# Expert weights of a gated two-layer stack: two large loads split into eight, issued one by one and later

## The diff under test

SyncE no longer issues the two loads at once behind the others. It waits until TensorE has finished `a_av.1:0`, then loads `w1` in four pieces of two experts (256 KB) and `w2` in four more; each piece is issued only when the one before it has landed. The two places that read the weights wait for all four pieces of their tensor. Work on the engines is unchanged.

```diff
+PARTS = 4
...
-                sp.dma_start(w1_s[:], w1).then_inc(ld_w1, 16)
-                sp.dma_start(w2_s[:], w2).then_inc(ld_w2, 16)
+                after(sp, "TensorE", "a_av", 0, 1)
+                for part, (dst, source, landed) in enumerate(((w1_s, w1, ld_w1), (w2_s, w2, ld_w2))):
+                    if part:
+                        sp.wait_ge(ld_w1, 16 * PARTS)
+                    for n in range(PARTS):
+                        if n:
+                            sp.wait_ge(landed, 16 * n)
+                        experts = slice(n * E // PARTS, (n + 1) * E // PARTS)
+                        sp.dma_start(dst[:, experts], source[:, experts]).then_inc(landed, 16)
                 for stage, k, g in steps_of("SyncE"):
...
-                        pe.wait_ge(ld_w1, 16)
+                        pe.wait_ge(ld_w1, 16 * PARTS)
...
-                        pe.wait_ge(ld_w2, 16)
+                        pe.wait_ge(ld_w2, 16 * PARTS)
```

## What the kernel has to compute

```python
x = x + tanh(g_xattn[0]) * _L0_xattn_ref(_layernorm(x), ctx, ctx, ...)      # 16 heads, squared scores
x = x + tanh(g_ffn[0])   * _L0_ffn_ref(_layernorm(x), w_gate, w_up, w_down)  # fp4 quantise, silu(gate) * up, down
x = x + tanh(g_xattn[1]) * _L1_xattn_ref(_layernorm(x), ctx, ctx, mask, ...) # one head, softmax
x = x + tanh(g_ffn[1])   * _L1_ffn_ref(_layernorm(x), ...)
...
def _moe(x, gW, gb, W1, b1, W2, b2):             # inside _L1_ffn_ref, after its attention; d = 128, f = 256, E = 8
    gates = softmax(xf @ gW + gb)
    top2_scores, top2_idx = top_k(gates, 2)
    w = (one_hot(top2_idx, E) * top2_scores[..., None]).sum(1)
    h = relu(einsum('nd,edf->enf', xf, W1) + b1[:, None, :])
    y = einsum('enf,efd->end', h, W2) + b2[:, None, :]
    return einsum('ne,end->nd', w, y)
```

## The kernel as it stood

| what | value |
|---|---|
| time, median of 3 runs (lowest to highest) | 125.44 us (123.7 to 125.57) |
| the profiled execution's own time | 124.83 us |
| span of its slowest core (core 2), from first to last instruction | 123.1 us |
| spans of the cores 0 to 7 | 121.4, 121.4, 123.1, 121.4, 122.1, 121.2, 121.9, 120.3 us |
| busy on core 2 | TensorE 87%, VectorE 65%, ScalarE 50%, GpSimd 29% |
| stop of TensorE inside `a_av.1:0`, put down to "issue", on cores 0, 2, 4, 7 | 1.89, 2.73, 2.16, 1.62 us; goes on at 20.83, 22.51, 21.49, 21.33 us |
| the same place on core 5 | no stop; granted clock 0.74 in 10 to 15 us, 0.50 in 15 to 20 us |
| granted clock on core 2 in 15 to 20, 20 to 25, 25 to 30, 30 to 35 us | 1.00, 0.88, 0.77, 1.00 |
| the same on core 0 | 1.00, 0.66, 1.00, 1.00 |
| DMA on core 2 in 10 to 15, 15 to 20, 20 to 25 us | 313, 240, 26 GB/s |
| issue of `w1` and of `w2` by SyncE | 9.35 and 9.74 us |
| first matmuls that read the expert weights (`xmT,w_s`) | 79.13 us |

### One profiled run, no edit

The page is one execution under the profiler, slowest core; times in us unless marked ns, Lnnn a source line. Parts: engine busy times, 40 slices in busy tenths (PEclk is TensorE's granted clock), DMA queues, the critical chain, the costliest instruction groups (busy, mean ns, idle before and its releaser), DMA issues.

```text
span 123.1 us, 2984 instructions; the slowest of 8 cores (120.3 to 123.1 us)
## 1 busy us (share of the span) xinstructions
PE 107.0 (87%) x1116; PEld 83.5 (68%) x1116; DVE 80.2 (65%) x266; ACT 61.3 (50%) x155; POOL 36.0 (29%) x55
## 2 busy tenths in 40 slices
PE   6988883699898987898877998899999999999940
PEld 4566652588676774575555766759998989989830
DVE  0314997158699987979999177499533747176582
ACT  1329093276837573643827923647593436325500
POOL 5200399957500075322405035300000200002312
PEclk9999999859999999999999999999999999999999
DMA  3989993000000000000000000000000000000011
GB/s 96 188 252 277 300 275 120 24 0 3 3 5 0 5 0 0 0 0 0 8 0 0 0 8 0 0 0 5 0 0 5 0 0 0 0 3 5 3 43 43
DMA packets 3551, 5.14 MB, mean 42 GB/s; under 512 B 1096, under 2 KB 2896, under 8 KB 3280
## 3 DMA queue, kind: packets, MB, share of 16 engines
q1 hardware_dynamic: 2832, 4.42, 12.5%
q10 hardware_dynamic: 704, 0.52, 1.8%
HBM read 4.68 MB, written 0.26 MB: 40 GB/s over the span
## 4 chain that ended last, share of the span: by engine, by line
PE 49%; DVE 9%; POOL 5%; ACT 4%; issue 3%; POOLq 0%; DVEq 0%
PE ps L917 44%; POOL rstd L252 2%; PE ps L1206 1%; PE ps L1110 1%; POOL xhb L288 1%; ACT sc L345 1%; PE ps L924 1%; DVE hh L739 1%; ACT PT L345 1%; DVE hh L735 1%; DVE vz L694 1%; ACT hqT L487 1%; DVE sc L755 1%; POOL xb L324 1%; DVE hh L664 1%
## 5 line engine op out<-in xcount | busy, mean ns | idle before, releaser
L345 ACT ACTIVATE PT<-ps,const 128x256 f32<-128x256 f32 x32 | 13.3, 474 | 11.1 <-PE ps L917 10.9
L917 PE MATMUL ps<-zeros 128*128 128x256 bf16 x101 | 16.8, 307 | 1.1 <-POOL zeros L219 1.1
L917 PE MATMUL ps<-xmT,w_s 128*128 128x256 f32 x64 | 17.1, 387 | 0.0
L917 PEld LDWEIGHTS ps<-w_s,PT 128*128 128x128 f32 x128 | 15.8, 192 | 0.9 <-ACT PT L345 0.2
L917 PE MATMUL ps<-w_s,PT 128*128 128x128 f32 x128 | 16.3, 277 | 0.0
L252 POOL TENSOR_TENSOR rstd<-mv,mhalf 128x2 f32<-128x2 f32 x10 | 7.7, 768 | 24.7 <-DVE mv L594 24.4
L917 PEld LDWEIGHTS ps<-zeros 128*128 128x128 bf16 x101 | 10.8, 111 | 4.5 <-issue 1.3
L867 DVE SCALAR_TENSOR_TENSOR acc<-ps,wgt,acc 128x128 f32<-128x128 f32 x28 | 9.0, 345 | 4.5 <-PE ps L917 4.3
L917 PEld LDWEIGHTS ps<-xmT,w_s 128*128 128x128 f32 x64 | 10.9, 191 | 1.4 <-issue 0.4
L259 POOL TENSOR_TENSOR rstd<-mv,mhalf 128x1 f32<-128x1 f32 x4 | 2.2, 558 | 20.7 <-DVE mv L887 20.7
L345 ACT ACTIVATE A<-ps 128x1024 f32<-128x1024 f32 x4 | 4.0, 1020 | 4.2 <-PE ps L917 4.2
(11 more groups left out here) (213 smaller groups left out, 236.8 us busy)
## 6 DMA issues: line engine op xcount, KB each, us to landing
w_s<-in_w SPq DMA_DIRECT2D x2, 1024.0 KB, 13.0
wraw<-in_ffn SPq DMA_DIRECT2D x1, 560.0 KB, 9.0
wdir<-in_wdir SPq DMA_DIRECT2D x1, 448.0 KB, 9.5
rows<-in_rows SPq DMA_DIRECT2D x1, 324.0 KB, 9.6
cT<-in_ctxT ACTq DMA_DIRECT2D x2, 128.0 KB, 4.4
out_dram<-res SPq DMA_DIRECT2D x4, 64.0 KB, 1.5
xin<-in_x SPq DMA_DIRECT2D x1, 128.0 KB, 3.4
w0T<-in_w ACTq DMA_DIRECT2D x1, 128.0 KB, 3.4
```

The source lines that it names most:

```text
L345: act.activation(dst, source, f, **kw).then_inc(done["ScalarE"][g], 1)
L917: return pe.matmul(o, l, r, start=start, stop=stop)
```

## Expected

Where the change acts, every engine but GpSimd was taken to wait for TensorE, itself stopped for a late instruction packet. Sum: 125.4 less about 2.5 gives 122.9 us; predicted 122.8 us, between 121.2 and 124.9 us.

## On the chip

The edit saved 1.3% of the run time.

The changed kernel takes 122.37 us (median of 20 runs, 121.47 to 123.56) against 124.19 us for the kernel before (median of 20 runs, 123.11 to 125.57). The ratio is 0.9866, with a 95% interval of 0.9837 to 0.9895, which leaves out runs disturbed on one die; it is 1.66 us of 124.19 us, a gain of 1.3%. The first three runs of the kernel before, 125.44 us in the median, had come out high.

The account below looks back on a forecast made before the run.

Parts of the forecast that it names:

- The main cause: TensorE's 2.73 us stop on core 2, after 28 of one stage's 32 matmuls, was instructions not arrived; the change removes it.
- What holds the packet up: An instruction packet waits behind 2 MB of expert weights landing at 22.4 to 22.7 us; TensorE goes on at 22.51 us.
- The clock behind the stop: Granted clock falls to 0.88 and 0.77 on core 2 after the stop, about 1.75 us; most of it goes too.
- How much is given back: 1.5 to 2.5 us remain at about 28 us; weight transposes can't start before GpSimd's scaling ends at 25.24 us.
- the forecast's wait of about 0.9 us for the residual input: GpSimd ends the residual input at 21.47 us, about 0.9 us after the earliest place where TensorE could use it.
- It carries to the end: The gain should last: core 2 leaves the stop 1.68 us behind core 0 and ends 1.7 us behind.
- The danger of the spread-out pieces: The stop returns at the next instruction packets, behind pieces spread to 50 us, and the clock falls there: 126 us.

## Review

### Why the prediction was right in its time, and where it was wrong

**The main cause, and that the gain comes from the stop: right.** The prediction read a stop of TensorE in the middle of one stage as instructions that had not arrived, late because of the expert weights, and this is the main cause of the gain. TensorE had stood still for 1.62 to 2.73 us in one attention stage, on seven of eight cores, and the change removes this. The stop was a late packet of instructions. Before, the first 16 KB packet in the span started 4.94 us after TensorE's first attention scores (median of the cores) and TensorE went on 1.2 to 1.5 us after its end; after the change it starts at 0.98 us and no core stops. Ten matmuls added ahead of the place moved the stop ten matmuls forward inside the stage, on all five cores that stopped. The Trainium skill, page "Runtime: NRT & Kernel Launch", section "Instruction fetch mechanics", says that instruction memory is refilled in blocks of 16 KiB, the next while the current one runs, at a cost that is mostly hidden. The packets here have 16,384 bytes; the cost was hidden on all cores after the change, and was a stop of 1.62 to 2.73 us on seven cores before it.

**What holds the packet up: right that it is the large loads, wrong that it waits for all of them.** The forecast put the packet behind the 2 MB of weights, because their landing, taken as 22.4 to 22.7 us, fitted the end of the stop at 22.51 us on core 2. That landing is a misreading: 13.0 us from issue to landing is the median of two loads, which landed at 20.6 and 24.5 us. The packet had ended at 21.18 us there, and the last weight packet ended at 24.10 us. With 1 MB more in the queue the transfers lasted 3.3 us longer on core 0 and the stop ended at 21.22 instead of 20.83 us; the packet started 5.03 us after the first scores, as before, and the kernel took 123.89 us, no longer than before. So the delay, about 4 us in the median, does not grow with what is still to come behind the packet. It goes rather with an amount that passes first: 1.32 to 1.49 MB between the first scores and the packet on all eight cores before the change, and 1.34 to 1.51 MB on seven of eight with 1 MB more. With ten more matmuls it scattered more, 0.76 to 1.55 MB, so this is a likeness and not a shown cause. The Trainium skill, page "DMA: Bandwidth & Descriptors", section "Queues, rings and completion order", says that a DMA engine goes round between the queues it has work for, packet by packet. The run with 1 MB more agrees in so far as the instruction packet did not wait for the other queue's end. Why so much passes before its turn is open. For the sign of the change it made no difference: weights out of the stretch, or only 256 KB of them at a time, both free the packet.

**Which part of the change does it: left unsaid, and either does.** The change both postpones the weights and cuts them up. With the weights postponed but whole the kernel took 122.62 us (ratio 0.9876), with the pieces started at once 122.78 us (0.9881), with both 122.37 us (0.9866). The intervals overlap widely.

**The clock behind the stop: right as a loss, not as a gain of its own.** The prediction counted about 1.75 us for the fall of the granted clock behind the stop. On cores 0, 1, 3 and 4 the granted clock fell to 0.66 to 0.75 of full speed in 20 to 25 us, after TensorE had stood still, and it took 5.30 or 5.31 us from the end of the stop to the transposes; core 7 stayed at full clock (2.4 GHz) and took 3.73 us. That is 1.57 us on core 0, close to the 1.75 us estimated. With the stop of 1.89 us TensorE lost 3.46 us there. But it could be given back only as far as other engines were ahead.

**How much is given back: the mis-sized term.** The forecast counted 1.5 to 2.5 us, and then took 2.5 us into the sum, because GpSimd's scaled weights were ready 2.56 us before TensorE used them on the one core that it looked at. On the eight cores they waited 1.04 to 2.97 us, 1.87 us in the median, and after the change 0.05 to 0.06 us on each. So the removed wait of about 1.8 us in the median, and not the time that TensorE lost, is what the change can give here. The median start of the transposes went from 26.12 to 24.16 us, 1.97 us sooner; the rest of it is that GpSimd's scaling ended 0.24 us sooner in the second trace. The time of the kernel, which the slowest core sets, fell by 1.66 us.

That last part is no work of the stop. One operation of GpSimd ahead of the scaling takes 0.65 or 1.82 us, by how close to it an operation of VectorE begins, and moves all behind it by about 1.2 us. It was long on five cores before, core 2 among them, and on two after; whether the change has a part in this or only the moment at which each core starts is not shown. It also answers the forecast's wait of about 0.9 us for the residual input: on the two long cores TensorE waited 1.10 and 1.11 us for it, on the six others not at all.

Swapping two of GpSimd's stages moved the transposes 0.3 us up and the gate matmuls not at all (15.14 us after the first scores, where it was 15.11 us), since VectorE's quantisation was just as late; only on the cores with the long operation did the gate matmuls come 0.25 us sooner. So two chains beside TensorE cap the gain.

That the forecast of 122.8 us came close to 122.37 us is luck. The gain was put at about 2.6 us and was 1.66 us, and the time it was taken from, 125.44 us, was 1.25 us above the later median of 124.19 us; the two errors largely cancel. The likelier of its outcomes, a gain of over 2% with a chance of 0.50, did not come: the gain was 1.3%.

**It carries to the end: right.** From the transposes to the last expert matmul core 0 kept 2.04 of 2.06 us and core 7 1.92 of 1.95 us. Where it is not kept, the clock is why: core 2 was 3.60 us ahead until 90 us and lost 1.7 us of it with a clock of 0.83 from 90 to 100 us. In each of the 20 executions of the changed kernel at least one core had a mean clock of 0.978 or less, and the slowest core sets the time.

**The danger of the spread-out pieces: did not come, though they delay a packet by more than was said.** A piece took 3.1 us from issue to landing (3 to 4 estimated), and the last packet of the weights ended at 43.5 to 47.6 us. The forecast had a piece of 256 KB hold up an instruction packet for about 1 us at most. The second instruction packet started 2.4 to 3.3 us after TensorE passed the place of the old stop on the seven cores where a piece was already flowing, and 0.60 us after it on core 7, where the packet came before the first piece's data. The difference, 1.8 to 2.7 us, is what a piece seems to cost a packet, and nothing waited for it. Even with both tensors loaded whole from 20 us, where the second packet started at 23.1 to 26.5 us on six cores, TensorE did not stop: it needs that packet later.

### What to carry to other kernels

A stop with no releaser in the middle of a run of equal matmuls, at the same record on core after core, is worth comparing with the times of the instruction packets; data that nobody needs yet can be moved away from them, or cut so that little of it is queued at once. Before summing the gain of such a stop, take on every core the margin by which the other inputs of the next joint stage are ready: here it was 1.87 us in the median, where TensorE had lost some 3.5 us on core 0. The median that a page gives for two loads need not be the time of either. A transfer's end that fits a stop's end on one core is not a cause: the cores side by side, and a run with more bytes, tell.

### What was not expected of the hardware

- The first instruction packet of 16 KB takes 0.9 to 1.6 us, and TensorE goes on 1.1 to 1.5 us after its end. Between the first scores and its start lie 0.98 us with the queues light and 4.94 us with 2 MB of weights under way, but 5.03 us with 3 MB. In the two loaded cases about 1.3 to 1.5 MB of other data passes first on all cores but one; with ten more matmuls it was 0.76 to 1.55 MB.
- A core on which the clock has fallen early can get past the place without a stop, since it arrives later than the packet: core 5 before the change, at a clock of 0.50, and three cores of the run with ten more matmuls. In that run it was no loss against a stop: they reached the weight transposes 11.1 to 11.5 us after their first scores, the five that stopped after 11.2 to 13.5 us.
- DMA traffic of 85 GB/s through 15 to 20 us left the work of TensorE, VectorE and GpSimd there as it was: the transposes start 10.10 or 11.30 us after the first scores with it and without it. The large transfers, at 232 to 313 GB/s, held up the instructions.
- A GpSimd operation of 0.65 us took 1.82 us wherever it began about 0.10 us before an operation of VectorE of 1.33 us. Begun 0.14 us or more before it, it stayed at 0.65 us. Why is open.
